# A mixture-of-experts loop regrouped by pairs of pages, with its page loads a whole round ahead

**Trace summary.** The page is one execution under the profiler, slowest core; times in us unless marked ns, Lnnn a source line. Parts: engine busy times, 40 slices in busy tenths (PEclk is TensorE's granted clock), DMA queues, the critical chain, the costliest instruction groups (busy, mean ns, idle before and its releaser), DMA issues. The chain is left out here.

```text
span 1717.4 us, 28595 instructions
## 1 busy us (share of the span) xinstructions
PE 1284.7 (75%) x9604; PEld 1103.4 (64%) x9605; DVE 874.9 (51%) x2544; ACT 678.9 (40%) x1619; POOL 660.1 (38%) x655
## 2 busy tenths in 40 slices
PE   3003996996996996996996996960299888888883
PEld 3002975974974975975975965850188777777772
DVE  4004087377278278278278377351344545555553
ACT  0004515515515515425425434410066555555551
POOL 4000010630720720620710711616177766666672
PEclk9556897996996996996996996975699999999996
DMA  9993001301301301301401300302666988999998
GB/s 321 340 337 118 29 1 57 112 30 58 122 20 58 129 14 58 122 27 53 134 24 44 132 4 15 122 7 87 160 195 203 322 297 305 315 341 333 317 314 316
DMA packets 136785, 257.34 MB, mean 150 GB/s; under 512 B 15440, under 2 KB 101808, under 8 KB 133552
## 3 DMA queue, kind: packets, MB, share of 16 engines
q1 hardware_dynamic: 59184, 114.04, 21.2%
q0 software_dynamic: 29184, 80.32, 12.5%
q10 hardware_dynamic: 48304, 61.48, 10.8%
HBM read 113.51 MB, written 142.12 MB: 149 GB/s over the span
## 5 line engine op out<-in xcount | busy, mean ns | idle before, releaser
L339 POOL DMA_INDIRECT slots_dram<-x2t,slot x288 | 284.4, 988 | 484.3 <-DVE slot L832 391.3
L1084 POOL DMA_INDIRECT y_dram<-ybuf,y_to x320 | 308.3, 963 | 176.2 <-DVE ybuf L1213 102.4
L1213 DVE SCALAR_TENSOR_TENSOR ybuf<-bank,weight,pages_in 128x256 f32<-128x256 f32 x320 | 152.7, 482 | 179.3 <-PE bank L1123 179.0
L1123 PE MATMUL bank<-vals_sb,hT 128*128 x640 | 204.9, 403 | 32.6 <-issue 14.9
L487 PE MATMUL bank<-QK 98*96 98x96 f32 x384 | 68.4, 335 | 192.9 <-DVE QK L896 176.2
L1114 PEld LDWEIGHTS bank<-xT,key 128*128 128x128 f32 x1280 | 199.0, 196 | 18.6 <-ACT xT L1150 0.7
L1114 PE MATMUL bank<-xT,key 128*128 128x128 f32 x1280 | 200.2, 280 | 0.3 <-ACT xT L1150 0.3
L487 PEld LDWEIGHTS bank<-QK 98*96 98x96 f32 x384 | 57.9, 239 | 219.9 <-issue 138.9
L561 PE MATMUL bank<-PT,XT 96*128 96x96 f32 x1536 | 182.5, 274 | 0.0
L561 PEld LDWEIGHTS bank<-PT,XT 96*128 96x128 f32 x1536 | 177.8, 192 | 0.0
L345 POOL TENSOR_TENSOR sv<-sv,mhalf 128x18 f32<-128x18 f32 x8 | 26.0, 3247 | 324.4 <-DVE sv L742 324.4
(11 more groups left out here) (165 smaller groups left out, 2157.4 us busy)
## 6 DMA issues: line engine op xcount, KB each, us to landing
pages_in<-slots_dram SPq DMA_DIRECT2D x80, 520.0 KB
slots_dram<-x2t ACTq DMA_DIRECT2D x26, 1560.0 KB, 15.9
y_in<-y_dram SPq DMA_DIRECT2D x48, 768.0 KB, 8.3
XB<-in_x SPq DMA_DIRECT2D x8, 2304.0 KB, 8.7
out_dram<-o_out ACTq DMA_DIRECT2D x48, 384.0 KB, 3.0
R<-rsum_row SPq DMA_DIRECT2D x8, 1152.0 KB, 6.5
y_dram<-ybuf,y_to POOLq DMA_INDIRECT x320
slots_dram<-x2t,slot POOLq DMA_INDIRECT x288
```

The costliest lines, as they stand in the source:

```text
L339: nc.gpsimd.indirect_dma_start(out=slots_d, out_offset=bass.IndirectOffsetOnAxis(ap=slot[:, t, k:k + 1], axis=0), in_=x2t[:, t, :], in_off ...
L1084: nc.gpsimd.indirect_dma_start(out=y_d, out_offset=bass.IndirectOffsetOnAxis(ap=y_to[:, u % UN:u % UN + 1], axis=0), in_=ybuf[:, u % UN, : ...
L1123: nc.tensor.matmul(bank[6 + u % 2][:, 0:C], hT[:, u % XR, :], vals_sb[:, bass.ds(e, 1), :], start=True, stop=True).then_inc(y_ready, 1)
L1213: stt(ybuf[:, u % UN, :], bank[6 + u % 2][:, 0:C], weight[:, r, u % PG:u % PG + 1], pages_in[:, r, u % PG, 0:C], ALU.mult, ALU.add).then_i ...
```

**Timings so far.**

| what | value |
|---|---|
| median of the timed runs | 1716.06 us |
| the profiled execution | 1719.16 us, span 1717.4 us |
| PE busy over the span | 1284.7 us (75%) |
| DVE / ACT / POOL busy | 874.9 / 678.9 / 660.1 us |
| DMA moved | 257.34 MB, mean 150 GB/s |
| `pages_in` loads | 80 of 520.0 KB |
| `y_in` chunk reads | 48 of 768.0 KB, 8.3 us to landing (median) |
| `out_dram` stores | 48 of 384.0 KB |
| `y_dram` scatters | 320, POOL busy 308.3 us |

**Computes.**

```python
# x: (8, 256, 48, 48); E = 32 experts, HID = 64, TOP_K = 2; all float32
x = x + _L0_conv_ref(_ln_c(x), ...)          # criss-cross attention over rows and columns
t = _to_tokens(x)                            # 8 * 2304 tokens of 256 channels
t = t + _L0_ffn_ref(_ln_t(t), ...)
x = _from_tokens(t, x)

def _L0_ffn_ref(x, expert_sel, keys, values):
    sel = sigmoid(xt @ expert_sel.T)
    sel_val, sel_idx = top_k(sel, 2)
    w = zeros((T, E)).at[arange(T)[:, None], sel_idx].add(sel_val)
    h = relu(einsum('td,edh->teh', xt, keys))
    out = einsum('teh,te,ehv->tv', h, w, values)
```

**Patch.** Pages are handled in pairs. For two pages there are one copy of the transposed data (128x512) and one relu (64x256), and one semaphore step each instead of two; the key copies stay one a page. A transposed pair fills a PSUM bank, two pairs have a bank each for the first product, and the second product rotates over four banks instead of two. The pipeline runs three pairs ahead instead of four pages. The buffer of loaded pages grows from 12 pages to 36, and a page group is loaded as soon as the group of the same place in the round before has been used. The chunk reads keep their place relative to the pages that are being computed. Bytes moved and arithmetic are the same.

```diff
@@ -972,25 +972,27 @@
         PG = 4
         RING = UN // PG
-        XR = 4
+        RIN = NT // PAGE * TOPK // PG
+        XP = 3
+        AHEAD = 3
         RP = NT // PAGE * TOPK
         ROUNDS = -(-NPAGE // RP)
         CK = 6
         CR = NT // P // CK
-        assert UN == PG * RING and UN % XR == 0 and RP % UN == 0 and NPAGE % PG == 0 and RP >= E
+        assert UN == PG * RING and RP == PG * RIN and RP % UN == 0 and NPAGE % PG == 0 and RP >= E
         keys_sb = sb("keys_sb", [P, CH, E, HID])
         vals_sb = sb("vals_sb", [P, E, C])
         mean_of = sb("mean_of", [P, P])
-        pages_in = sb("pages_in", [P, RING, PG, ROW])
-        xT = sb("xT", [P, XR, CH, P])
-        key = sb("key", [P, XR, CH + 1, HID])
-        hT = sb("hT", [P, XR, P])
+        pages_in = sb("pages_in", [P, RIN, PG, ROW])
+        xT = sb("xT", [P, XP, 2, CH, P])
+        key = sb("key", [P, XP, 2, CH + 1, HID])
+        hT = sb("hT", [P, XP, 2, P])
         ybuf = sb("ybuf", [P, UN, C])
         y_to = sb("y_to", [P, UN], U32)
-        second = sb("second", [P, RING, PG])
-        part = sb("part", [P, RING, 2, PG])
-        weight = sb("weight", [P, RING, PG])
+        second = sb("second", [P, RIN, PG])
+        part = sb("part", [P, RIN, 2, PG])
+        weight = sb("weight", [P, RIN, PG])
         y_in = sb("y_in", [P, CK, CR, TOPK * C])
         o_out = sb("o_out", [P, CK, CR, C])
         y_tok = y_d[0:NA, :].rearrange("(b p n r k) c -> b n p r (k c)", b=B, p=P, n=CK, r=CR, k=TOPK)
@@ -1050,25 +1052,33 @@
                     sp.sem_inc(sp_passed, 1)
                 sp.dma_start(y_in[:, c], y_tok[bass.ds(b, 1), c].rearrange("o p r c -> (o p) r c")).then_inc(y_loaded[c], 16)
+            def all_sent(j):
+                for u in range(UN):
+                    sp.wait_ge(y_sent[u], sends(j, 0))
+                sp.sem_inc(sp_passed, 1)
             def turn(j, pages, b):
-                groups = pages // PG
-                for q in range(groups):
-                    if q >= RING or not (isinstance(j, int) and j == 0):
-                        sp.wait_ge(y_kept, j * RP + (q * PG + PG - UN))
+                for q in range(pages // PG):
+                    if not (isinstance(j, int) and j == 0):
+                        sp.wait_ge(y_kept, (j - 1) * RP + (q * PG + PG))
                         sp.sem_inc(sp_passed, 1)
                     d = slots_d[bass.ds(j * (RP * PAGE) + q * PG * PAGE, PG * PAGE), :]
-                    sp.dma_start(pages_in[:, q % RING], d.rearrange("(g p) n -> p g n", p=P)).then_inc(pages_loaded[q % RING], 16)
-                    if b is not None and q >= RING:
-                        if q == RING:
-                            for u in range(UN):
-                                sp.wait_ge(y_sent[u], sends(j, 0))
-                            sp.sem_inc(sp_passed, 1)
-                        load_chunk(b, q - RING, isinstance(b, int) and b == 0)
-                if b is not None:
-                    for c in range(max(groups - RING, 0), CK):
-                        load_chunk(b, c, isinstance(b, int) and b == 0)
-            rounds(sp, turn)
+                    sp.dma_start(pages_in[:, q], d.rearrange("(g p) n -> p g n", p=P)).then_inc(pages_loaded[q], 16)
+                    if b is not None and q < CK:
+                        if q == 0:
+                            all_sent(j - 1)
+                        load_chunk(b, q, isinstance(b, int) and b == 0)
+            turn(0, RP, None)
+            turn(1, RP, None)
+            turn(2, RP, None)
+            turn(3, RP, 0)
+            with sp.Fori(4, ROUNDS - 1) as j:
+                turn(j, RP, j - 3)
+            turn(ROUNDS - 1, NPAGE - RP * (ROUNDS - 1), ROUNDS - 4)
+            all_sent(ROUNDS - 1)
+            for c in range(CK):
+                load_chunk(B - 2, c, False)
             for u in range(UN):
                 sp.wait_ge(y_sent[u], 16 * len(range(u, NPAGE, UN)))
             sp.sem_inc(sp_passed, 1)
@@ -1098,61 +1108,67 @@
             pe.wait_ge(keys_centred, 4)
             pe.wait_ge(vals_loaded, 16)
-            def transpose(j, u):
-                if u % PG == 0:
-                    pe.wait_ge(pages_loaded[u // PG % RING], sends(j, u) + 16)
-                for c in range(CH):
-                    last = nc.tensor.transpose(bank[u % 2][:, c * P:(c + 1) * P],
-                                               pages_in[:, u // PG % RING, u % PG, c * P:(c + 1) * P], ident[:])
+            def transpose(j, k):
+                if k % 2 == 0:
+                    pe.wait_ge(pages_loaded[k // 2 % RIN], (j + k // (RP // 2)) * 16 + 16)
+                for h in range(2):
+                    for c in range(CH):
+                        last = nc.tensor.transpose(bank[k % 2][:, (h * CH + c) * P:(h * CH + c + 1) * P],
+                                                   pages_in[:, k // 2 % RIN, k % 2 * 2 + h, c * P:(c + 1) * P], ident[:])
                 last.then_inc(page_turned, 1)
-            def up(j, u):
-                pe.wait_ge(page_kept, j * RP + (u + 1))
-                for c in range(CH):
-                    last = nc.tensor.matmul(bank[2 + u % 4][:, 0:P], key[:, u % XR, c:c + 2, :], xT[:, u % XR, c, :],
-                                            start=(c == 0), stop=(c == CH - 1))
+            def up(j, k):
+                pe.wait_ge(page_kept, j * (RP // 2) + (k + 1))
+                for h in range(2):
+                    for c in range(CH):
+                        last = nc.tensor.matmul(bank[2 + k % 2][:, h * P:(h + 1) * P], key[:, k % (RP // 2) % XP, h, c:c + 2, :],
+                                                xT[:, k % (RP // 2) % XP, h, c, :], start=(c == 0), stop=(c == CH - 1))
                 last.then_inc(hid_ready, 1)
-            def down(j, u, e):
-                pe.wait_ge(hT_kept, j * RP + (u + 1))
-                if u >= 2 or not (isinstance(j, int) and j == 0):
-                    pe.wait_ge(y_kept, j * RP + (u - 1))
-                nc.tensor.matmul(bank[6 + u % 2][:, 0:C], hT[:, u % XR, :], vals_sb[:, bass.ds(e, 1), :],
-                                 start=True, stop=True).then_inc(y_ready, 1)
+            def down(j, k, es):
+                pe.wait_ge(hT_kept, j * (RP // 2) + (k + 1))
+                for h in range(2):
+                    if k >= 2 or not (isinstance(j, int) and j == 0):
+                        pe.wait_ge(y_kept, j * RP + (2 * k + h - 3))
+                    nc.tensor.matmul(bank[4 + (2 * k + h) % 4][:, 0:C], hT[:, k % XP, h, :], vals_sb[:, bass.ds(es[h], 1), :],
+                                     start=True, stop=True).then_inc(y_ready, 1)
             def turn(j, pages, b):
                 if isinstance(j, int) and j == 0:
-                    for u in range(4):
-                        transpose(j, u)
-                        if u >= 1:
-                            up(j, u - 1)
+                    for k in range(AHEAD):
+                        transpose(j, k)
+                        if k >= 1:
+                            up(j, k - 1)
                 more = pages == RP
-                for u in range(pages):
-                    if more or u + 4 < pages:
-                        transpose(j, u + 4)
-                    if u % PG == 0:
-                        own = experts(mybir.EngineType.PE, j, u)
-                    down(j, u, own[u % PG])
-                    if more or u + 3 < pages:
-                        up(j, u + 3)
+                for k in range(pages // 2):
+                    if more or k + AHEAD < pages // 2:
+                        transpose(j, k + AHEAD)
+                    if k % 2 == 0:
+                        own = experts(mybir.EngineType.PE, j, 2 * k)
+                    down(j, k, own[k % 2 * 2:k % 2 * 2 + 2])
+                    if more or k + AHEAD - 1 < pages // 2:
+                        up(j, k + AHEAD - 1)
             rounds(pe, turn)
         @block.scalar
         def _(act):
-            def keep_page(j, u, e):
-                nc.scalar.copy(key[:, u % XR, 0:CH], keys_sb[:, :, bass.ds(e, 1), :].rearrange("p c o h -> p c (o h)"))
-                act.wait_ge(page_turned, j * RP + (u + 1))
-                nc.scalar.copy(xT[:, u % XR], bank[u % 2][:, 0:C].rearrange("p (c t) -> p c t", c=CH)).then_inc(page_kept, 1)
-            def keep_hidden(j, u):
-                act.wait_ge(hid_ready, j * RP + (u + 1))
-                nc.scalar.activation(hT[0:HID, u % XR, :], bank[2 + u % 4][0:HID, 0:P], ACT.Relu).then_inc(hT_kept, 1)
+            def keep_pages(j, k, es):
+                for h in range(2):
+                    nc.scalar.copy(key[:, k % (RP // 2) % XP, h, 0:CH],
+                                   keys_sb[:, :, bass.ds(es[h], 1), :].rearrange("p c o h -> p c (o h)"))
+                act.wait_ge(page_turned, j * (RP // 2) + (k + 1))
+                nc.scalar.copy(xT[:, k % (RP // 2) % XP], bank[k % 2][:].rearrange("p (h c t) -> p h c t", h=2, c=CH)).then_inc(page_kept, 1)
```

(50 more changed lines are left out.)

**Estimate beforehand.** It took six of nine rounds as bound mostly by traffic. Two 9 us gains from load distance, less 1 to 2 us at the start, made net 16 us: 1700 us, 1683 to 1714 in 8 of 10 cases.

**After the run.** The edit saved 1.1% of the run time.

The changed kernel takes 1700.56 us (median of 7 runs, 1699.16 to 1706.36). The kernel before, run beside it, took 1718.93 us, and the ratio is 0.9892 with a 95% interval of 0.9873 to 0.991: about 18 us faster.

The account below looks back on a forecast made before the run.

Parts of the forecast that it names:

- What bounds the loop: Expert loop: six of nine rounds bound mostly by traffic, DMA share 0.92 to 0.98, 1.43 us a page; bytes moved stay the same.
- the pace of 1.18 us: Early rounds without combine traffic: GpSimd starts about 8.5 page scatters in 10 us, 1.18 us a page, DMA share 0.73.
- Merged copies and relus off the path: ScalarE saves fixed time but waits 104.8 us for the up matmuls, so nothing there sets the end; no gain counted.
- The four banks: TensorE's second products: four output banks take away only the 6.1 us in which TensorE waits for evictions.
- The distance: Page loads 36 ahead: 3.2 MB shifted into the first two rounds, 9 us; fewer page stalls in crowded rounds, some 9 us.
- The cost at the start: Start of the expert loop: nine loads compete with the first scatters, costing 1 to 2 us.
- The way to be slower: Combining rounds: page loads delay chunk reads, VectorE waits 4 us in each of seven, 1729 us; slower given chance 0.07.
- the lost 9 us of the crowded rounds: Crowded rounds: fewer page stalls raise DMA share from about 0.92 toward 0.95, some 9 us of 310; lost in the slower case.

**Why the time came out near the forecast, and which steps were wrong.**

**The main cause.** The change is 18 us faster because of two of its parts, and the second works only behind the first. Loading pages further ahead takes away TensorE's waits for pages (23.0 us before, 2.6 after); alone it gave a ratio of 0.9955, about 8 us. Four output banks in PSUM, the buffer in which TensorE leaves its products, then let TensorE finish up to four products while VectorE waits for a scatter to land; with single pages, the far loads and four banks the ratio was 0.9891, that of the full change (0.9892), and with the pairs but two banks it was 0.9963. Four banks with the loads 12 pages ahead gave 1.001 (0.9982 to 1.0038), nothing that could be measured. Grouping by pairs, one copy and one relu for two, added nothing that could be measured either.

**What bounds the loop: half right.** The forecast took the crowded rounds, those that also read back and add results (from the third on), as bound mostly by traffic, and the early rounds at 1.18 us a page. The DMA share did rise in the crowded rounds, 0.93 to 0.95, about as forecast, and a page went from 1.44 to 1.36 us. But the share alone does not tell the pace: from 1400 to 1640 us the pairs with two banks had 0.97 and 174 pages, the full change 0.95 and 176. And the pace of 1.18 us was misread from a count of nine operations in a 10 us window, whose ends cut the first and the last: the 7.56 us that they keep GpSimd busy are 7.9 operations. GpSimd's scatter takes 0.96 us and the next begins 0.30 us after its end: 1.26 us a page. Before and after, the early rounds run at this pace; only with the pairs and the loads 12 pages ahead did they not (53 pages in 80 us). An estimate of the floor of the whole loop is 320 x 1.26 = 403 us. From the first scatter to the last it took 446.5 us before and 427.7 us after.

**Merged copies and relus off the path: right.** The forecast gave them nothing, as ScalarE is not what sets the end. Two copies of 365 ns each became one of 578 ns, but ScalarE waits for TensorE, 146.0 us before and 172.2 us after. TensorE's own pace did not change either: in undisturbed stretches it takes 1.10 us a page (1489.11, 1490.21 us: the starts of second products before) and 2.20 us a pair after (1482.19, 1484.39).

**The four banks, valued at nothing in the sum (at most 6.1 us of TensorE's waits): the wrong step.** The 6.1 us were counted from 1370 us on; over the second phase they were 11.5. Reading the wait of one engine for the other priced the banks as they worked before, when TensorE was late and VectorE waited for it. Once the pages came early the roles changed: VectorE waited for scatters, and TensorE's waits for evictions (until VectorE has taken a product out of its bank) rose to 44.0 us with two banks. Even then that wait was no measure of the gain: with four banks it was 37.3 us with single pages and 46.6 with pairs. What the two added banks removed is VectorE's wait for products, 112.6 us to 23.8 with single pages and 117.7 to 30.5 with pairs. The banks were then worth 11 to 12 us by the ratios (0.9963 to 0.9892 with pairs, 0.9955 to 0.9891 without, 0.7% and 0.6% of 1718 us). The profiles, one for each kernel, put it lower: from the issue of the keys' load, the first transfer of the second phase, to the end it took 499.4 us before, 487.6 with the distance alone, 482.7 with the banks added and 482.1 with everything, so 5 us. Part of the difference lies ahead of the second phase, which began latest in the profiled runs of the two kernels with 36 pages ahead and two banks (1221.1 and 1225.4 us); whether by chance was not tested. Which of the two sizes is right stays open, as the intervals of the ratios are up to 0.4% to either side; both say that the banks pay.

**The distance, valued at 18 us in the sum (9 by moving traffic into the first rounds, 9 by fewer stalls): mis-sized.** It measured 8 us in the timed runs and 12 us in the profiles. The traffic did move, the share in the last 41 us of scatters fell from 0.89 to 0.72, but the pace there only went from 28 to 31 pages, where GpSimd's 1.26 us a page sets it. The distance alone gave the same 31 pages at a share of 0.72. The 32 pages of the last round gain at most 32 x (1.46 - 1.32) = 4.5 us by this, an estimate, not 9. And 24 pages ahead, with half the traffic moved, gave the same time (1700.43 us, and 481.2 us for the second phase), so distance beyond covering the latency of the loads is worth nothing that could be measured.

**The cost at the start, 1 to 2 us for nine loads in flight instead of three: not shown.** From the issue of the keys' load to the first scatter it takes 29.9 us before and 31.4 us after, which fits. But the two other kernels with three loads in flight, both with four banks and 12 pages ahead, took 31.2 us with pairs and 31.8 with single pages, and the one with nine loads, single pages and four banks 30.1. The 1.5 us are therefore no more than what differs between profiles anyway.

**The way to be slower, VectorE waiting 4 us in each of seven rounds for late chunk reads, 1729 us: it did not come.** Chunk reads, the transfers that bring results back to be added, land 6.1 us after issue (8.3 before, medians), and up to 1640 us VectorE waits 3.5 us for them, where before it had no such wait. With single pages, far loads and four banks they landed after 9.2 us, and the time was the same. They are now 23.6% of the chain from 1400 to 1640 us, so they are close. The 1729 us did not add up either: on the forecast's 1700 us, 28 us of waits and the lost 9 us of the crowded rounds make 1737.

So the forecast of 1700 us was met by a sum that had 18 us for the distance, which measured 8 to 12, and nothing for the banks, which measured 5 to 12. That the two errors cancelled is luck. By the waits and the chain, what now holds the crowded rounds is the landing of scatters out of a ring of 12 results, 5.7 us each after issue (median from 1400 to 1640 us). The Trainium skill, page "DMA: Bandwidth & Descriptors", section "Anatomy of one DMA — SWDGE (gpsimd) path", gives a fixed part of about 2 us, most of it the confirmation of the last byte, plus the bytes at 436 GB/s; for the 131 KB of a page that is an estimate of 2.3 us. In the early rounds, at a DMA share of 0.70, the trace agrees, 2.4 us; in the crowded rounds, at 0.95, the measurement is more than twice the estimate:

```profile
y_dram<-ybuf,y_to POOLq DMA_INDIRECT x64, 2.4
```

```profile
y_dram<-ybuf,y_to POOLq DMA_INDIRECT x176, 5.7
```

These are the scatters of the changed kernel from 1260 to 1340 us and from 1400 to 1640 us: how many, and the median from issue to landing. Whether a longer ring of results would bring more was not tried.

**What to carry to other kernels.**

A wait list prices a buffer only for the order of lateness that it shows: ask which engine will be late once the first stall is gone, and what then separates it from its neighbours. A load distance has to cover the latency of the load counted from where the consumer reads, not from where the ring ends, so deeper software pipelining (here pairs, three ahead) uses up distance: the pairs with loads only 12 pages ahead cost 5%. Two errors of a sum can cancel, so a time near the forecast does not show that its terms were right; runs with one part at a time do. Find the slowest fixed pace in a quiet stretch from the distance between the starts of two operations, not from a count in a short window.

**What the runs showed of the hardware that was not expected.**

GpSimd's indirect DMA costs it 1.26 us for 128 rows of 1 KB whether DMA is at 0.29 (the scatters of the first phase, before, from 1170 to 1190 us) or at 0.93 (the changed kernel from 1480 to 1490 us). Here are two steps of the first phase, then two of the second before, and two of it after:

```profile
1170.65 0.96 POOL L339 DMA_INDIRECT slots_dram<-x2t,slot  x1 [0.30 <-issue]
1171.91 0.96 POOL L339 DMA_INDIRECT slots_dram<-x2t,slot  x1 [0.30 <-issue]
```

```profile
1485.38 0.95 POOL L1084 DMA_INDIRECT y_dram<-ybuf,y_to  x1 [0.35 <-issue]
...
1486.64 0.96 POOL L1084 DMA_INDIRECT y_dram<-ybuf,y_to  x1 [0.30 <-DVE ybuf L1213]
```

```profile
1483.21 0.96 POOL L1094 DMA_INDIRECT y_dram<-ybuf,y_to  x1 [0.30 <-issue]
...
1484.48 0.96 POOL L1094 DMA_INDIRECT y_dram<-ybuf,y_to  x1 [0.30 <-issue]
```

How long a scatter takes to land did differ between the rounds: 2.4 us at a share of 0.70 and 5.7 us at 0.95 (medians, after).

The first phase, which no kernel here changes, ended at different times in the profiled runs: the keys' load was issued between 1216.4 and 1225.4 us. These 9 us are half of the measured gain, so the profiles were compared from that point on.
